# Dispatch phase of a mixture-of-experts kernel: gate applied to transposed tokens, first groups routed first, buffer zeroed in long rows

## The chip, the cores and the metric

The kernel runs on one core of a Trainium2 chip. The metric is the time of one execution in microseconds (us) on the device. Before the change it is 1203.59 us, the median of three runs between 1203.01 and 1204.12. The engines in the text are TensorE (PE, weight loads PEld), VectorE (DVE), ScalarE (ACT), GpSimd (POOL) and SyncE (SP), which here only issues DMAs.

## The reference

The input `x` has 32 sequences (batches) of 128 tokens with 128 features. A first block multiplies each batch by a gate, then a mixture of experts works on the result, then follow a recurrence and two layers of attention and feed-forward. What matters here is the gate and the dispatch to the experts:

```python
h = silu(q_pool @ W1.T + b1)
gate = sigmoid(h @ W2.T + b2)[:, None, :]
# Haar levels, scaled by the gate, put together again; in effect v * (1 + gate)
...
w, idx = _gate(xf, wg)            # softmax, 4 of 8 groups kept, 4 of 32 experts per token
pos = (jnp.cumsum(oh, axis=0) * oh).sum(-1) - 1
keep = pos < cap                  # cap = 640 slots per expert
dest = jnp.where(keep, fe * cap + pos, E * cap)
xe = xp[buf_tok].reshape(E, cap, DIM)     # unused slots hold zeros
z = silu(xf @ sw1) * (xf @ sw3) @ sw2     # shared expert
```

The position of a token in its expert's buffer depends on all tokens before it, so the groups of tokens are routed in order.

## The kernel before

The kernel is four phases with a barrier between them: dispatch, experts, recurrence, trunk. Only the first one, `dispatch_phase` (L202), is touched. Each engine has its own program in it, written out by hand, and semaphores tie them together.

SyncE (L263) issues the small loads, four loads of token rows `xtok` (8 batches each), the shared expert's weights, then five fills of the buffer `xbuf` with zeros (L277), then all weights of the later phases (`r.load`, L193), and at last the indices and weights of each group.

TensorE (L341) transposes the small weights, makes the gate, and multiplies a matrix of ones with diagonal matrices `diag` that VectorE builds from the gate (L357), so that the gate of a batch stands in every partition of `p_b`. VectorE multiplies `xtok` by it (L440) into `x1tok`. TensorE transposes this (L364), ScalarE copies it to `x1T` (L324), and logits are made from `x1T` (L371). All eight groups of four batches pass through this before VectorE begins to route.

VectorE then routes one group after the other (L453 to L527): some 60 small instructions, each behind the last, from the maximum of the logits (L459) over an exponential on ScalarE (L320), the choice of groups and experts, and a count over tokens on TensorE (L392, L393) to the slots `dest` (L526). The shared expert's step for the same group (L398 to L403, L334, L336, L451) lies between.

GpSimd (L290) writes the zeros once into `ds_zero` (L291), and then, group by group, waits for `dest` and issues 16 indirect stores (scatters), each of 128 token rows of 512 bytes into `xbuf` (L301). Scatters of batch b (b below 5) also wait for fill number b. `xbuf` has 640 = 5 x 128 slots per expert; fill number i zeroes slots 128 i to 128 i + 127 of all experts, and a token of batch b can reach no slot beyond those of fill b. The next phase loads `xbuf` after the barrier.

Two kinds of later DMA are spoken of below: `r_xc` (L193, four loads into 32 partitions each) and `tr_t<-tr_ut` (attention, copies within the on-chip memory from and to 32 partitions).

Of the kernel before, what the change touches and what calls it, by code (L numbers as in the profile page):

```python
# [196 lines left out]
NG = 8  # L197
GB = B // NG
J = NG


def dispatch_phase(nc, a, r, xbuf, idx_tm, w_tm, zT):  # L202

    with ExitStack() as ctx:
# [4 lines left out]
        diag = kit.sb("diag", [D, B, D])  # L209
# [35 lines left out]
        p_c = kit.ps("p_c", [128, 2, E, GB])  # L245
        p_s = kit.ps("p_s", [128, 512])

        s_x = [kit.sem(f"xload{q}") for q in range(4)]
        s_small, s_cst, s_sw = kit.sem("small"), kit.sem("cst"), kit.sem("sw")
        s_zero, s_fill = kit.sem("zero"), [kit.sem(f"fill{i}") for i in range(CAP // N)]  # L250
        s_smallT, s_smallc = kit.sem("smallT"), kit.sem("smallc")
        s_h, s_hs, s_g, s_gs = kit.sem("h"), kit.sem("hs"), kit.sem("g"), kit.sem("gs")
        s_diag, s_b, s_x1 = kit.sem("diag"), kit.sem("b"), kit.sem("x1")
# [9 lines left out]
        def _(sp):  # L263
            xv = a["x"].rearrange("b n d -> n b d")
            sp.dma_start(cond[:, :], a["cond_1024"]).then_inc(s_small, 16)
            sp.dma_start(W1[:, :], a["L0_cond_W1"]).then_inc(s_small, 16)
            sp.dma_start(W2[:, :], a["L0_cond_W2"]).then_inc(s_small, 16)
            sp.dma_start(wg[:, :], a["L0_ffn_wg"]).then_inc(s_small, 16)
            sp.dma_start(b1[:, :], a["L0_cond_b1"].rearrange("(d o) -> d o", o=1)).then_inc(s_small, 16)
            sp.dma_start(b2[:, :], a["L0_cond_b2"].rearrange("(d o) -> d o", o=1)).then_inc(s_small, 16)  # L270
            for q in range(4):
                sp.dma_start(xtok[:, 8 * q:8 * q + 8, :], xv[:, 8 * q:8 * q + 8, :]).then_inc(s_x[q], 16)
# [34 lines left out]
        def _(act):  # L307
            act.dma_start(cst[:, :], a["c_route"]).then_inc(s_cst, 16)

            act.wait_ge(s_warm, 1)  # L310
            act.activation(warm[:, 1:2], warm[:, 0:1], ACT.Sigmoid)
            act.wait_ge(s_small, 96)
            act.wait_ge(s_h, 1)
            act.activation(sig[:, :], p_s[:, 0:32], ACT.Sigmoid, bias=b1[:, 0:1]).then_inc(s_sig, 1)
            act.wait_ge(s_g, 1)
# [6 lines left out]
            for j in range(J):  # L322
                act.wait_ge(s_t, j + 1)
                act.activation(x1T[:, 4 * j:4 * j + 4, :], p_t[:, j % 2, :].rearrange("p (b n) -> p b n", b=4),  # L324
                               ACT.Copy).then_inc(s_x1T, 1)
                if j == 2:
                    exp(0)
            for g in range(NG):
                if g >= 1:
                    exp(g)  # L330
                act.wait_ge(s_zh, g + 1)
                if g >= 1:
# [4 lines left out]
                               p_t[:, 0, :].rearrange("p (b n) -> p b n", b=4), ACT.Copy).then_inc(s_zc, 1)  # L337
            act.wait_ge(s_zc, J)

        @block.tensor  # L340
        def _(pe):  # L341
            pe.wait_ge(s_small, 96)
            pe.wait_ge(s_cst, 16)
            pe.transpose(p_s[:, 128:160], cond[:, :], ident[0:B, 0:B])
            pe.transpose(p_s[:, 160:192], wg[:, :], ident[0:E, 0:E])
            pe.transpose(p_s[:, 192:320], W1[:, :], ident)
            pe.transpose(p_s[:, 320:448], W2[:, :], ident).then_inc(s_smallT, 1)
            pe.wait_ge(s_smallc, 4)
            pe.matmul(p_s[:, 0:32], W1T[:, :], condT[:, :], start=True, stop=True).then_inc(s_h, 1)
            pe.wait_ge(s_hs, 1)  # L350
            pe.matmul(p_s[:, 32:64], W2T[:, :], hT[:, :], start=True, stop=True).then_inc(s_g, 1)
            def gates(j):

                pe.wait_ge(s_diag, j + 1)
                if j >= 2:
                    pe.wait_ge(s_x1, j - 1)
# [17 lines left out]
            for j in range(5):  # L374
                gates(j)
# [11 lines left out]
            for g in range(NG):  # L387
# [8 lines left out]
                if g >= 1:  # L396
                    pe.wait_ge(s_zm, g)
# [1619 lines left out]
```

## Time and profile before

| | |
|---|---|
| time, median of 3 | 1203.59 us |
| profiled execution, its own time | 1206.34 us |
| its span, from the first to the last instruction | 1204.6 us |
| TensorE busy in the span | 920.9 us (76%) |
| VectorE busy | 857.8 us (71%) |
| GpSimd busy | 670.0 us (56%) |
| dispatch phase | 0 to 212.9 us |

The profile is one execution of the program, taken by the hardware profiler. A line of a timeline gives start, duration, engine, source line, operation, output<-inputs, and in brackets how long the engine was idle before it and what released it. "q" behind an engine's name means its sequencer, which issues DMAs.

### The profile page before, as it was taken

Reading aid. Unit: us, or ns where it says so; the run is one execution under the profiler, and the core shown is the slowest. Engines: PE = TensorE matmul, PEld = TensorE weight load, DVE = VectorE, ACT = ScalarE, POOL = GpSimd, SP = SyncE. Lnnn points to the kernel's source line nnn. Section 1 sums busy time; section 2 is a strip of 40 time slices with the busy share of each in tenths; the row PEclk is TensorE's granted clock in tenths of the full one; section 3 lists DMA queues with packets and bytes.
Section 4 is the critical chain, followed back from the end, with each engine's and each line's share of the span. In section 5 each row is a group of like instructions: output and inputs, shape, how many; then the busy total and the mean of one; then the engine's idle time right before and its main releaser. Section 6 shows DMA issues by size and latency. Waiting matters only on the chain.

```text
span 1204.6 us, 21098 instructions
## 1 busy us (share of the span) xinstructions
PE 920.9 (76%) x5877; PEld 669.7 (56%) x5937; DVE 857.8 (71%) x2053; ACT 607.4 (50%) x1747; POOL 670.0 (56%) x639
## 2 busy tenths in 40 slices
PE   7332310899936666568999999989989999999897
PEld 5110000899925555435777677655557767776664
DVE  6777730677744444358999999578779999996685
ACT  3312200344402222238888888733468888888332
POOL 1577776344367777446666666413146666664232
PEclk9655655799955555579999999999989999999998
DMA  9971111777622222123222222002022222220001
GB/s 269 258 197 51 50 51 44 190 242 249 213 58 53 51 52 52 36 70 74 69 71 71 71 72 71 2 14 57 1 71 71 71 71 71 69 67 8 10 27 35
DMA packets 107435, 100.31 MB, mean 83 GB/s; under 512 B 29666, under 2 KB 78028, under 8 KB 107340
## 3 DMA queue, kind: packets, MB, share of 16 engines
q1 hardware_dynamic: 99004, 82.18, 25.5%
q0 software_dynamic: 8192, 16.76, 5.0%
q8 instruction: 43, 0.70, 0.3%
q14 instruction: 52, 0.43, 0.1%
q10 hardware_dynamic: 144, 0.25, 0.1%
HBM read 33.94 MB, written 31.65 MB: 54 GB/s over the span
## 4 chain that ended last, share of the span: by engine, by line
PE 39%; issue 7%; DVE 5%; ACT 2%; POOL 2%; SPq 1%; DMA 0%; POOLq 0%; DVEq 0%
PE tr_p_s L1283 5%; PE tr_p_t L1294 5%; PE tr_ring L1322 4%; PE tr_p_o L1310 4%; PE tr_ring L1225 3%; PE tr_ring L1228 2%; PE tr_ring L1226 2%; PE tr_p_s L1279 2%; PE tr_p_o L1462 2%; PE tr_ring L1266 1%; PE tr_ring L1247 1%; SPq L1069 1%; ACT tr_pr L1552 1%; PE tr_ring L1236 1%; PE tr_ring L1267 1%
## 5 line engine op out<-in xcount | busy, mean ns | idle before, releaser
L1552 ACT ACTIVATE tr_pr<-tr_p_s,tr_bias,tr_sc 128x128 f32<-128x128 f32 x512 | 227.1, 459 | 13.1 <-DVE tr_bias L1781 12.9
L1117 POOL TENSOR_TENSOR tr_pr<-tr_pr,tr_rinv 128x512 f32<-128x512 f32 x128 | 132.5, 1041 | 116.5 <-DVE tr_rinv L1789 116.5
L301 POOL DMA_INDIRECT xbuf<-ds_x1tok,ds_dest x128 | 130.6, 1020 | 74.3 <-issue 39.9
L786 POOL DMA_INDIRECT rc_rows<-obuf,r_ix x128 | 123.8, 967 | 48.7 <-issue 38.7
L894 ACT ACTIVATE rc_hr<-rc_p_w,r_bias 128x32 f32<-128x32 f32 x128 | 36.7, 287 | 140.7 <-PE rc_p_w L877 140.7
L1111 POOL TENSOR_TENSOR tr_kT<-tr_kT,tr_t 128x512 f32<-128x512 f32 x64 | 81.6, 1276 | 45.0 <-DMA tr_t<-tr_ut 43.0
L1552 ACT ACTIVATION_READ_ACCUMULATOR tr_pr<-tr_p_s,tr_bias,tr_sc 128x1 f32 x512 | 105.7, 206 | 0.0
L1708 DVE TENSOR_TENSOR tr_ut<-tr_ring,r_tab 128x512 f32<-128x512 f32 x128 | 87.5, 684 | 19.5 <-ACT tr_sq L1513 15.8
L1563 ACT ACTIVATE tr_prT<-tr_p_t 128x512 f32<-128x512 f32 x128 | 77.1, 602 | 46.1 <-PE tr_p_t L1294 45.8
L1111 POOL TENSOR_TENSOR tr_qT<-tr_qT,tr_t 128x512 f32<-128x512 f32 x64 | 87.6, 1378 | 21.4 <-DMA tr_t<-tr_ut 17.5
L1776 DVE TENSOR_REDUCE tr_nm<-tr_p_s 128x4 f32<-128x512 f32 x128 | 81.9, 681 | 23.7 <-PE tr_p_s L1283 23.7
L1513 ACT ACTIVATE tr_sq<-tr_ring 128x512 f32<-128x512 f32 x128 | 76.4, 599 | 37.7 <-PE tr_ring L1228 32.9
L877 PE MATMUL rc_p_w<-rc_hr,r_Wh 128*128 128x32 f32 x254 | 71.1, 374 | 24.8 <-ACT rc_hr L894 24.8
L877 PEld LDWEIGHTS rc_p_w<-rc_hr,r_Wh 128*128 128x128 f32 x254 | 66.2, 321 | 33.6 <-ACT rc_hr L894 33.5
L1294 PE MATMUL tr_p_t<-r_cst,tr_pr 128*128 128x128 f32 x512 | 81.4, 281 | 4.4 <-ACT tr_prT L1563 3.5
L1283 PEld LDWEIGHTS tr_p_s<-tr_kT,tr_qT 64*128 64x128 f32 x1024 | 62.9, 189 | 27.5 <-issue 27.5
L1283 PE MATMUL tr_p_s<-tr_kT,tr_qT 64*128 64x128 f32 x1024 | 75.3, 287 | 0.0
L1310 PE MATMUL tr_p_o<-tr_prT,tr_vt 128*64 128x128 f32 x1024 | 70.0, 279 | 1.4 <-ACT tr_prT L1563 1.4
L1225 PE MATMUL tr_ring<-tr_hh,r_wqkv_high 128*128 128x512 f32 x128 | 60.4, 472 | 13.2 <-DVE tr_kT L1710 5.3
L1294 PEld LDWEIGHTS tr_p_t<-r_cst,tr_pr 128*128 128x128 f32 x512 | 56.6, 140 | 24.6 <-issue 11.9
L1310 PEld LDWEIGHTS tr_p_o<-tr_prT,tr_vt 128*64 128x64 f32 x1024 | 54.6, 136 | 21.4 <-issue 17.2
L1322 PE MATMUL tr_ring<-tr_oT,r_wo 128*128 128x256 f32 x256 | 60.6, 379 | 0.0
(225 smaller groups left out, 2323.3 us busy)
## 6 DMA issues: line engine op xcount, KB each, us to landing
tr_t<-tr_ut SPq DMA_DIRECT2D x512, 64.0 KB, 2.0
xbuf<-ds_zero SPq DMA_DIRECT2D x5, 2048.0 KB, 17.6
ex_xe<-xbuf SPq DMA_DIRECT2D x32, 320.0 KB, 3.1
obuf<-ex_oe SPq DMA_DIRECT2D x32, 320.0 KB, 2.3
ex_we<-in_L_ffn_w SPq DMA_DIRECT2D x96, 64.0 KB, 2.6
ds_xtok<-in_x SPq DMA_DIRECT2D x4, 512.0 KB, 6.1
xbuf<-ds_x1tok,ds_dest POOLq DMA_INDIRECT x128
r_xc<-in_x SPq DMA_DIRECT2D x4, 512.0 KB
```

The costliest lines, as they stand in the source:

```text
L301: pool.indirect_dma_start(xbuf, bass.IndirectOffsetOnAxis(ap=dest[:, b, k:k + 1], axis=0), x1tok[:, b, :], None, bounds_check=SLOTS - 1, o ...
L786: pool.indirect_dma_start(rows[:, u, k, :], None, obuf, bass.IndirectOffsetOnAxis(ap=r.ix[:, c, k:k + 1], axis=0)).then_inc(s_g[u], 16)
L877: pe.matmul(p_w[u % 2][:, B * t:B * t + B], Wh[:, :], prev, start=False, stop=True, skip_group_check=True).then_inc(s_mm, 1)
L1111: pool.tensor_tensor(to, to, t2[:, n % HOPS, :], ALU.add).then_inc(a.add, 1)
L1117: pool.tensor_tensor(pr[:, b % 2, j, :, :], pr[:, b % 2, j, :, :], rinv[:, b % 2, j, :, None].to_broadcast([N, 4, N]), ALU.mult).then_inc( ...
L1225: pe.matmul(to[:, :], r.wqkv_high[:, layer, q:q + 128], high, start=True, stop=False)
L1283: m = pe.matmul(to[j][:, 128 * c:128 * c + 128], qT[rows, g % 2, c, toks], kT[rows, g % 2, c, toks], start=False, stop=True, skip_group_ch ...
L1294: t = pe.transpose(p_t[:, 128 * c:128 * c + 128], pr[:, b % 2, j, c, :], ident)
L1310: m = pe.matmul(p_o[64 * j:64 * j + 64, 128 * c:128 * c + 128], vt[:, g % 2, u, DH * h:DH * h + DH], prT[:, j, c, :], start=True, stop=Tru ...
L1322: m = pe.matmul(to[:, 0:256], r.wo[:, layer, c, :], oT[:, p % 2, c, :, :].rearrange("p b n -> p (b n)"), start=(c == 0), stop=(c == 3))
L1552: e = act.activation(pr[:, b % 2, j, c, :], p_s[half(b, j) % 3][:, 128 * c:128 * c + 128], ACT.Exp, scale=sc8[:, g % 2, u, j, c:c + 1], bi ...
L1708: dve.tensor_tensor(ut[:, n % HOPS, :].rearrange("p (b n) -> p b n", b=4), src, r.tab[:, layer, t + 1, None, :].to_broadcast([128, 4, N]), ...
```

## The change

Only `dispatch_phase` changes.

- The gate is applied after the transposition: TensorE transposes the input `xtok`, VectorE multiplies the transposed tokens in PSUM by the gate, which now is one value per partition and batch, into `x1T`. `diag` and its products are gone. TensorE transposes `x1T` back into `p_b`, and ScalarE copies that to `x1tok`.
- Groups 0 and 1 are routed as soon as their own tokens are there; the gating of later groups is put between the steps of routing. The shared expert's steps all come behind group 3, two for each of the groups 4 to 7.
- Small loads come in another order, one is issued by ScalarE, and their waits are apart. Token loads are five: 4, 4, 8, 8, 8 batches.
- The buffer is zeroed by 20 DMAs in place of 5. Each writes rows of 16 KB (32 slots of one expert) from 32 partitions of `ds_zero`. Token loads stand between the fills.

```diff
+            parts = 4
+            fill_to = xbuf.rearrange("(e i q m) d -> i q e (m d)", e=E, q=parts, m=N // parts)
+            def fill(i):
+                for q in range(parts):
+                    sp.dma_start(fill_to[i, q], zero[E * q:E * q + E, :]).then_inc(s_fill[i], 16)
...
+            tokens(0, 0, 4)
+            tokens(1, 4, 8)
+            sp.wait_ge(s_zero, 1)
+            fill(0)
+            fill(1)
+            tokens(2, 8, 16)
+            fill(2)
+            fill(3)
+            tokens(3, 16, 24)
+            fill(4)
+            tokens(4, 24, 32)
...
-            sp.wait_ge(s_zero, 1)
-            for i in range(CAP // N):
-                sp.dma_start(xbuf.rearrange("(e i n) d -> i n e d", e=E, n=N)[i],
-                             zero[:, :].rearrange("p (e d) -> p e d", d=D)).then_inc(s_fill[i], 16)
...
             for g in range(NG):
+                pool.wait_ge(s_x1, g + 1)
                 pool.wait_ge(s_dest, g + 1)
...
-                        pool.wait_ge(s_fill[b], 16)
+                        pool.wait_ge(s_fill[b], 64)
...
+            def keep_tokens(j):
+                act.wait_ge(s_b, j + 1)
+                act.activation(x1tok[:, 4 * j:4 * j + 4, :], p_b[:, j % 2, :].rearrange("p (b d) -> p b d", b=4),
+                               ACT.Copy).then_inc(s_x1, 1)
...
+            def gated(j):
                 bs = slice(4 * j, 4 * j + 4)
-                dve.tensor_tensor(diag[:, bs, :], ident[:, None, :].to_broadcast([128, 4, 128]),
-                                  g1T[:, bs][:, :, None].to_broadcast([128, 4, 128]), ALU.mult).then_inc(s_diag, 1)
...
+                dve.wait_ge(s_t, j + 1)
+                dve.tensor_tensor(x1T[:, bs, :], p_t[:, j % 2, :].rearrange("p (b n) -> p b n", b=4),
+                                  g1T[:, bs][:, :, None].to_broadcast([128, 4, 128]), ALU.mult).then_inc(s_x1T, 1)
...
+            gated(0)
+            route(0, [1])
+            route(1, [2, 3])
+            route(2, [4, 5])
+            route(3, [6, 7])
+            for g in range(4, NG):
+                shared_expert(2 * (g - 4))
+                route(g, [])
+                shared_expert(2 * (g - 4) + 1)
```

On SyncE, at the start of the program, the row of DMAs was this (a tile's name, then the shape of one DMA and how often it stands):

```order
5 L269 DMA ds_b<-in_L_cond_b 128x1
6 L270 DMA ds_b<-in_L_cond_b 128x1
7 L272 DMA ds_xtok<-in_x 128x8x128 x4
8 L274 DMA ds_sw<-in_L_ffn_sw 128x128 x3
9 L277 DMA xbuf<-ds_zero 128x32x128 x5
10 L193 DMA r_xc<-in_x 32x32x128 x4
```

and is now this:

```order
5 L279 DMA ds_b<-in_L_cond_b 128x1
6 L269 DMA ds_xtok<-in_x 128x4x128 x2
7 L273 DMA xbuf<-ds_zero 32x4096 x8
8 L269 DMA ds_xtok<-in_x 128x8x128
9 L273 DMA xbuf<-ds_zero 32x4096 x8
10 L269 DMA ds_xtok<-in_x 128x8x128
11 L273 DMA xbuf<-ds_zero 32x4096 x4
12 L269 DMA ds_xtok<-in_x 128x8x128
13 L292 DMA ds_sw<-in_L_ffn_sw 128x128 x3
```

The fills moved ahead of three of the token loads and of the shared expert's weights, and the shape of one went from 128 partitions with 32 pieces to 32 partitions with one piece of 4096 numbers.

On VectorE, the way from the gate `ds_g1T` to the routing of group 0 was this:

```order
12 L426 TENSOR_SCALAR ds_g1T<-ds_gateT 128x32
13 L429 TENSOR_TENSOR ds_diag<-r_cst,ds_g1T 128x512 x3
14 L440 TENSOR_TENSOR ds_x1tok<-ds_xtok,ds_p_b 128x512
15 L429 TENSOR_TENSOR ds_diag<-r_cst,ds_g1T 128x512
...
23 L429 TENSOR_TENSOR ds_diag<-r_cst,ds_g1T 128x512
24 L440 TENSOR_TENSOR ds_x1tok<-ds_xtok,ds_p_b 128x512 x3
25 L459 TENSOR_REDUCE ds_r<-ds_p_s 128x4
26 L460 TENSOR_TENSOR ds_sc<-ds_p_s,ds_r 128x128
27 L462 TENSOR_REDUCE ds_r<-ds_sc 128x4
```

and is now this:

```order
12 L478 TENSOR_SCALAR ds_g1T<-ds_gateT 128x32
13 L483 TENSOR_TENSOR ds_x1T<-ds_p_t,ds_g1T 128x512
14 L507 TENSOR_REDUCE ds_r<-ds_p_s 128x4
15 L508 TENSOR_TENSOR ds_sc<-ds_p_s,ds_r 128x128
16 L483 TENSOR_TENSOR ds_x1T<-ds_p_t,ds_g1T 128x512
17 L512 TENSOR_REDUCE ds_r<-ds_sc 128x4
```

Sixteen instructions stood between the gate and the first reduction of routing; now one does, and the gating of the next group follows the subtraction, before the reduction that waits for the exponential.

## Rows read from the trace of the kernel before

**Rows 1.** Table of windows: start:end, length, then each engine's busy us, clock, DMA share, GB/s.

```profile
20.00:30.00 10.00, 10.00 (x84) 9.03 (x82) 8.04 (x32) 4.73 (x8) 0.00 (x0) 1.00 0.98 291
...
64.00:70.00 6.00, 3.85 (x6) 1.31 (x6) 5.58 (x15) 0.00 (x0) 4.78 (x5) 0.50 1.09 370
...
100.00:160.00 60.00, 18.89 (x30) 6.14 (x30) 45.70 (x161) 14.08 (x16) 46.60 (x45) 0.59 0.16 49
160.00:208.00 48.00, 2.08 (x2) 0.50 (x2) 0.81 (x2) 1.02 (x1) 34.46 (x36) 0.50 0.15 48
```

**Rows 2.** Timeline of GpSimd, 0 to 213 us.

```profile
0.74 3.51 POOL L291 MEMSET ds_zero<- 128x4096 f32 x1 [0.29 <-POOLq L2008]
37.10 1.21 POOL L301 DMA_INDIRECT xbuf<-ds_x1tok,ds_dest  x1 [32.85 <-DVE ds_dest L526]
...
57.94 0.97 POOL L301 DMA_INDIRECT xbuf<-ds_x1tok,ds_dest  x1 [0.30 <-issue]
...
208.22 0.97 POOL L301 DMA_INDIRECT xbuf<-ds_x1tok,ds_dest  x1 [0.31 <-issue]
212.92 0.20 POOL L635 MEMSET ex_zero<- 128x128 f32 x1 [3.72 <-POOLq L110]
```

**Rows 3.** The page: a costly group (busy, mean ns | idle, releaser) and two DMA issues.

```profile
L301 POOL DMA_INDIRECT xbuf<-ds_x1tok,ds_dest x128 | 130.6, 1020 | 74.3 <-issue 39.9
...
xbuf<-ds_zero SPq DMA_DIRECT2D x5, 2048.0 KB, 17.6
...
ds_xtok<-in_x SPq DMA_DIRECT2D x4, 512.0 KB, 6.1
```

**Rows 4.** Timeline of all engines, the early chain, 5 to 37 us.

```profile
5.23 0.31 PE L344 MATMUL ds_p_s<-r_cst,r_cond 32*128 32x32 f32 x1 [5.23 <-DMA ds_b<-in_L_cond_b]
...
7.05 0.64 PE L349 MATMUL ds_p_s<-ds_condT,ds_W1T 128*128 128x32 f32 x2 [0.78 <-DVE ds_W2T L419]
...
9.48 0.18 DVE L426 TENSOR_SCALAR ds_g1T<-ds_gateT 128x32 f32<-128x32 f32 x1 [1.05 <-ACT ds_gateT L316]
...
12.55 0.69 DVE L440 TENSOR_TENSOR ds_x1tok<-ds_xtok,ds_p_b 128x512 f32<-128x512 f32 x1 [0.96 <-PE ds_p_b L357]
...
17.14 0.60 PE L364 MATMUL ds_p_t<-r_cst,ds_x1tok 128*128 128x128 f32 x4
...
22.30 0.28 DVE L459 TENSOR_REDUCE ds_r<-ds_p_s 128x4 f32<-128x128 f32 x1
...
23.29 0.29 DVE L462 TENSOR_REDUCE ds_r<-ds_sc 128x4 f32<-128x128 f32 x1 [0.38 <-ACT ds_sc L320]
...
35.89 0.23 DVE L526 TENSOR_SCALAR ds_dest<-ds_destf,r_cst 128x16 int32<-128x16 f32 x1
```

**Rows 5.** Timelines of VectorE and TensorE, groups 1 and 2, 44 to 76 us.

```profile
53.34 0.46 DVE L526 TENSOR_SCALAR ds_dest<-ds_destf,r_cst 128x16 int32<-128x16 f32 x1
...
58.40 0.29 DVE L462 TENSOR_REDUCE ds_r<-ds_sc 128x4 f32<-128x128 f32 x1 [3.70 <-ACT ds_sc L320]
...
68.16 1.91 PE L399 MATMUL ds_p_b<-ds_x1T,ds_sw 128*128 128x512 f32 x2
```

**Rows 6.** DMA view, 49 to 61 us: total, queues (packets, MB, share of 16 engines), issues.

```profile
DMA packets 4234, 2.58 MB, mean 215 GB/s; under 512 B 201, under 2 KB 4090, under 8 KB 4234
...
q1 hardware_dynamic: 3953, 1.99, 88.3%
q0 software_dynamic: 281, 0.59, 25.7%
...
r_xc<-in_x SPq DMA_DIRECT2D x2, 512.0 KB
```

**Rows 7.** DMA view, 560 to 620 us (attention).

```profile
q1 hardware_dynamic: 3120, 4.26, 29.3%
...
tr_t<-tr_ut SPq DMA_DIRECT2D x66, 64.0 KB, 2.0
```

**Rows 8.** DMA view, 12 to 20 us (token loads and the first fill).

```profile
DMA packets 5360, 2.71 MB, mean 338 GB/s; under 512 B 76, under 2 KB 5360, under 8 KB 5360
```

More of the change, by code:

```diff
@@ L337, in _ @@
                                p_t[:, 0, :].rearrange("p (b n) -> p b n", b=4), ACT.Copy).then_inc(s_zc, 1)
+            exp(0)
+            keep_tokens(0)
+            keep_tokens(1)
+            for g in range(1, 4):
+                exp(g)
+                keep_tokens(2 * g)
+                keep_tokens(2 * g + 1)
+            for g in range(4, NG):
+                shared_expert(2 * (g - 4))
+                exp(g)
+                shared_expert(2 * (g - 4) + 1)
             act.wait_ge(s_zc, J)
@@ L369, in logits, with tokens, count @@
                 for i in range(4):
-                    to = p_l[:, 4 * j + i, :] if j > 0 else p_s[:, E * i:E * i + E]
+                    if j == 0:
+                        to = p_s[:, E * i:E * i + E]
+                    elif j == 1:
+                        to = p_c[:, 2, :, :].rearrange("p e b -> p (e b)")[:, E * i:E * i + E]
+                    else:
+                        to = p_l[:, 4 * j + i, :]
                     m = pe.matmul(to, x1T[:, 4 * j + i, :], wgT[:, :], start=True, stop=True)
                 m.then_inc(s_l, 1)
-            for j in range(5):
-                gates(j)
-            tokens_T(0)
-            gates(5)
-            tokens_T(1)
-            logits(0)
-            gates(6)
-            gates(7)
-            for j in range(2, J):
-                tokens_T(j)
-                logits(j - 1)
-            logits(J - 1)
-            pe.wait_ge(s_sw, 48)
-            for g in range(NG):
+            def tokens(j):
+                if j >= 2:
+                    pe.wait_ge(s_x1, j - 1)
+                for i in range(4):
+                    t = pe.transpose(p_b[:, j % 2, 128 * i:128 * i + 128], x1T[:, 4 * j + i, :], ident)
+                t.then_inc(s_b, 1)
+            def count(g):
                 pe.wait_ge(s_M, g + 1)
@@ L394, in _, with shared_expert @@
                           start=True, stop=True).then_inc(s_c, 1)
[L395 to L396 removed]
+            def shared_expert(g):
+                x1 = x1T[:, 4 * g:4 * g + 4, :].rearrange("p b n -> p (b n)")
+                if g == 0:
+                    pe.wait_ge(s_x1, J)
+                else:
                     pe.wait_ge(s_zm, g)
[L398 to L399 removed]
+                pe.matmul(p_b[:, 0, :], sw[:, 0, :], x1, start=True, stop=True)
+                pe.matmul(p_b[:, 1, :], sw[:, 1, :], x1, start=True, stop=True).then_inc(s_zh, 1)
                 pe.wait_ge(s_zm, g + 1)
@@ L403, in _ @@
                 pe.matmul(p_t[:, 0, :], sw[:, 2, :], zh[:, :], start=True, stop=True).then_inc(s_zo, 1)
+            inputs_T(0)
+            inputs_T(1)
+            logits(0)
+            tokens(0)
+            logits(1)
+            tokens(1)
+            count(0)
+            inputs_T(2)
+            inputs_T(3)
+            for g in range(1, 4):
+                count(g)
+                logits(2 * g)
+                tokens(2 * g)
+                logits(2 * g + 1)
+                tokens(2 * g + 1)
+                if g < 3:
+                    inputs_T(2 * g + 2)
+                    inputs_T(2 * g + 3)
+            pe.wait_ge(s_sw, 48)
+            for g in range(4, NG):
+                shared_expert(2 * (g - 4))
+                count(g)
+                shared_expert(2 * (g - 4) + 1)
         @block.vector
```

94 lines of the change are left out of this document (40 added, 54 removed).

## The prediction

> **What bounds the kernel now.** I started with the table of windows, which gives each engine's busy time by stage. From 37 us to 208 us only GpSimd is steadily busy: 46.60 of 60 us in 100:160 and 34.46 of 48 us in 160:208, where VectorE, ScalarE and TensorE have 0.81, 1.02 and 2.08 us left to do [rows 1]. The timeline of GpSimd says what it does: 128 indirect stores (scatters) of token rows into `xbuf`, L301, the first at 37.10, the last at 208.22; I number them from 0 [rows 2]. The page puts them at 1020 ns each, and nearly all their idle time down to "issue" [rows 3]; with the 0.30 us between two of them the whole train, 171.1 us for 127 steps, runs at 1.35 us a step. The next phase starts 4.7 us after the last one [rows 2]. So the dispatch phase lasts as long as: the start of the first scatter, plus any time in which a scatter must wait, plus a train whose length the change does not touch. All 128 scatters remain, with the same rows.
>
> What released the first one? `ds_dest` of group 0, made by VectorE at 35.89 + 0.23 = 36.12; GpSimd follows 0.98 later [rows 4, 2]. The later groups come in time: VectorE has group 1 at 53.80 [rows 5], while scatter 16, its first, starts at 57.94 [rows 2], and it needs less time per group than 16 scatters take.
>
> There is a second condition. Scatters of batch b below 5 wait for the zero fill number b of `xbuf`. Before, five fills of 2048 KB run at 291 GB/s (20:30) [rows 1, 3] and no scatter waits long for them. A gain in the first scatter turns this around: fill 4 is needed by scatter 16.
>
> **The early chain.** Before: TensorE starts at 5.23, when the last small load lands; the gate `ds_g1T` is there at 9.66; then eight products with the diagonals pass over VectorE; routing of group 0 starts at 22.30 and takes 13.82 us to 36.12 [rows 4].
> - Small loads in another order: the hidden layer of the gate no longer waits for four copies but two, and the second bias is issued one DMA of 0.47 us earlier. TensorE's first layer came 1.82 us after its start (7.05 against 5.23) [rows 4]; after, it starts when b2 lands, about 4.75, plus two transposes, about 5.45. From it to the end of `ds_g1T` it took 2.61 us; so 8.06 instead of 9.66: 1.6 us earlier.
> - `diag`, 8 VectorE instructions of 0.68 us, and 8 products for `x1tok` of the same size go. Instead 8 gatings of PSUM (L483 of the new file, 128x512, priced as L440's 0.68 us) make `x1T` directly, and only the first stands before routing. The transposes of the input wait for its landing (issued at about 3.1, and 512 KB took 6.1 us at the median [rows 3], so a half-size load some 4.3) and for the gate's last product: about 7.5. Then 0.60 for four transposes, 0.69 for the gating [rows 4], four logits behind the second four transposes, and some 0.2 between engines each time: routing starts near 9.75.
> - Routing itself: 13.82, plus 0.3 because gating 1 (0.68) fills the wait for the exponential, of which 0.38 was idle. `ds_dest` at 23.9, first scatter possible at 24.85: 12.25 us earlier than 37.10.
> - ScalarE copies `x1tok` back from PSUM behind the exponential (an instruction of the same shape as L440's); GpSimd's new wait for it is met by about 12 us for batch 0, and pairs of groups stay ahead. Cost nothing.
>
> **The fills, which then decide.** All fills stand behind two quarter-size token loads, and two more token loads of 512 KB stand ahead of fill 4. Each fill is now 4 DMAs, each from 32 partitions of `ds_zero` with rows of 16 KB, in place of 128 partitions with rows of 512 bytes. No trace row shows exactly this transfer, so I bound its rate. I write R for everything the DMA engines move while the fills run, scatters included.
> - Above: 128 partitions, rows up to 6 KB, 64:70: 370 GB/s [rows 1].
> - No change: 291 GB/s, what the old fills did [rows 1].
> - Short rows from DRAM into 32 partitions: `r_xc`, which follows the fills. 49:61: 215 GB/s in all, with the engines 88.3% + 25.7% taken, so they were no less busy than in the fills [rows 6]. Below: its own 1.99 MB by its share of 12 us is 188 GB/s.
> - Long rows (2 KB) from 32 partitions of SBUF: `tr_t<-tr_ut` in the attention, 560:620. 4.26 MB at 29.3% of 60 us is 4.26 / (0.293 x 60) = 242 GB/s at a full share [rows 7].
> Loads with 512-byte rows over 128 partitions ran at 338 GB/s (12:20) [rows 8], so with 32 partitions the same piece costs about twice as much once the scatters' 49 GB/s [rows 1] are taken off 215. The two nearest rows share the 32 partitions with the new fill, and one of them has long rows as well; I take their middle, R = 228. The Trainium skill says why, in "SBUF — State Buffer", Door 1 (the DMA port swizzle): partitions 0 to 31 reach only 8 of 16 ports, and 64 reach no more than 32 do; its figures are 189 GB/s at 1 MiB and 218 at most. Rows 6 and 7 agree in kind; by R = 218 the sum below would give +6.5 us, so it speaks against this change more than my value does.
>
> The sum for fill 4:
> - Fills start moving at about 6.4: `ds_zero` is ready at 4.25 [rows 2], 0.52 MB of tokens at 338 GB/s is ahead. Token loads 2 and 3, 1.05 MB: 3.1 us. From the last byte to the scatter: 1.0 landing (estimate) + 0.98 as at the first scatter. Together 11.5.
> - Bytes: 5 fills x 2.097 = 10.49 MB, and 16 scatters x 65.5 KB (128 rows of 512 bytes) = 1.05 MB: 11.54 MB / 228 = 50.6 us.
> - Scatter 16 starts at 62.1. Before it started at 57.94. So +4.2 us, and all behind it moves by as much.
> The break-even is R = 11.54 / (57.94 - 11.5) = 249 GB/s. Fills 1, 2 and 3 also hold scatters, but inside the same sum.
>
> What else could be late: the second token load lands behind fills 0 and 1, about 29, so VectorE stands some 5 us before gating 2; group 1 is then ready near 44, needed at 62. Token load 3 lands near 51, and group 2 is ready near 66, needed at 83. In groups 4 to 7 VectorE does two shared-expert steps per group: 13.8 + 3.7 for the exponential behind a table load [rows 5] + 2 x 0.68 + about 5.5 (two products of 1.91 us [rows 5], a third and ScalarE's step) is 24.4, against 21.5 for GpSimd's 16 scatters. It ends group 7 near 174, GpSimd wants it near 191. Hidden, with 17 us to spare. Everything after the phase is the same code with the same loads.
>
> The profiled execution took 1206.34, with a span of 1204.6; the sum is a difference within its span, which I put on the median of the runs, 1203.59: **1207.8 us**.
>
> **Rivals.**
> - *Long rows run free* (faster). If the narrow source costs nothing, R is 337 or more, fill 4 never holds a scatter, scatter 16 starts at 24.85 + 20.84 = 45.7, and the whole 12.25 us are won: 1191.3. For it: 370 GB/s with long rows; against it: both 32-partition rows. The Trainium skill, "DMA: Bandwidth & Descriptors", section on measured bandwidth, has large transfers at up to 425 GB/s, but over 128 partitions; with that R the result would be the same 1191.3, since the first scatter then binds.
> - *Half-way* (faster). The DMA engines drift apart, so that some read one set of 32 partitions and some another; R = 297, scatter 16 starts at 50.4, -7.5: 1196.1. For it: row 7's 242 GB/s lies above what half of 370 would be; against it: nothing in the order of issue sets them apart.
> - *As slow as `r_xc` alone* (slower). R = 195 gives 70.7, +12.8: 1216.4. For it: scatters read the same side of the memory as the fills do; against it: its rows are short.
> - *VectorE becomes the bound* in groups 4 to 7, where the fills run free: it would have group 7 at 163, GpSimd wants it at 175. An error of over 12 us in my sum for those groups is needed; with 15 us, 3 of the gain go and 1194 is left.
>
> **How the numbers follow.** Narrow fills bind as summed: 0.55; its own range is 1203 to 1211 (R from 250 down to 214, and 1 us either way for the start). Free: 0.27. Half-way: 0.08. Slower still: 0.08. VectorE, or something not seen here: 0.02, counted as slower. The measurement tells about 0.2%, 2.4 us, from no change. Of the forecast's 0.55, 0.37 lies above +2.4 us, 0.17 within and 0.01 below; half-way gives 0.06 faster and 0.02 within. Faster 0.27 + 0.06 + 0.01 = 0.34; same 0.19; slower 0.37 + 0.08 + 0.02 = 0.47. The range goes down to the free case and up to R near 205: 1190.8 to 1213.
>
> **What would show it.** In the profile after: the first scatter near 25 (24 to 27); scatters 4, 8, 12 and 16 with idle time ended by `xbuf<-ds_zero`, scatter 16 near 62; 200 to 245 GB/s through 8 to 60 us. If instead scatter 16 starts near 46 with 300 GB/s or more, the rate was wrong. If the last scatter is not 150 us behind scatter 16, something in the train is.

## The result and the profile after

The change made the kernel a little faster: the median of 12 runs is 1201.78 us (1196.91 to 1205.3), beside 1203.89 us (1203.01 to 1208.75) for 12 runs of the kernel before. The ratio of the times is 0.9955, with a 95% interval of 0.9935 to 0.9974, so about 0.45% or 5.4 us are gained. The size is known only roughly: the two medians lie 2.1 us apart and the two means 3.2, since the runs of the kernel before fall into two groups, eight between 1203.0 and 1204.5 and four between 1207.1 and 1208.8. All of these say faster. The forecast was 1207.8, slower by 4.2. The profiled execution of the changed kernel took 1204.27 us with a span of 1202.5, against 1206.34 and 1204.6.

The timeline of GpSimd after the change, cut to scatters 0, 12, 16 and 127 and the first instruction of the next phase (L301 is now L316):

```profile
25.98 1.21 POOL L316 DMA_INDIRECT xbuf<-ds_x1tok,ds_dest  x1 [21.73 <-issue]
...
45.42 0.97 POOL L316 DMA_INDIRECT xbuf<-ds_x1tok,ds_dest  x1 [3.46 <-DMA xbuf<-ds_zero]
...
56.90 0.97 POOL L316 DMA_INDIRECT xbuf<-ds_x1tok,ds_dest  x1 [6.69 <-DMA xbuf<-ds_zero]
...
202.76 0.97 POOL L316 DMA_INDIRECT xbuf<-ds_x1tok,ds_dest  x1 [0.30 <-issue]
...
207.43 0.20 POOL L694 MEMSET ex_zero<- 128x128 f32 x1 [3.70 <-POOLq L110]
```

Beside [rows 2] three things are to be read here.

- The first scatter starts 11.12 us earlier (37.10 to 25.98), nearly as forecast.
- The fills take it back. Scatters 12 and 16, the first of batches 3 and 4, wait 3.46 and 6.69 us for theirs, and scatter 16 stands at 56.90, only 1.04 us earlier than before. The table of what GpSimd waited for has the same 10.1 us, in two waits:

```profile
POOL xbuf L316 <- issue: 62.0, 124, 21.7
POOL xbuf L316 <- DMA xbuf<-ds_zero: 10.1, 2, 6.7
```

  (engine, line and what it waited for; total us, times, longest)
- From scatter 16 to the last the train takes 145.86 us, where it took 150.28. That gives the other 4.4 us, and the next phase starts 5.49 us earlier (212.92 to 207.43).

The page has the same shortening in the mean of a scatter, 1020 ns before [rows 3] and 990 now. It also shows a fill as four DMAs:

```profile
L316 POOL DMA_INDIRECT xbuf<-ds_x1tok,ds_dest x128 | 126.7, 990 | 72.7 <-issue 62.0
...
xbuf<-ds_zero SPq DMA_DIRECT2D x20, 512.0 KB, 8.9
```

The windows give the rate (columns as in [rows 1]; the last is GB/s of all DMA engines):

```profile
6.00:56.00 50.00, 17.78 (x78) 15.12 (x78) 35.83 (x129) 5.16 (x11) 16.51 (x16) 1.00 0.99 266
10.00:17.00 7.00, 4.70 (x21) 3.89 (x20) 5.55 (x20) 1.45 (x3) 0.00 (x0) 1.00 1.01 279
17.00:25.00 8.00, 0.39 (x2) 0.13 (x2) 7.37 (x29) 0.00 (x0) 0.00 (x0) 1.00 0.98 279
26.00:40.00 14.00, 5.38 (x27) 4.98 (x27) 11.89 (x41) 0.48 (x1) 10.95 (x11) 1.00 0.99 252
```

The DMA share is 0.98 or more in each of these stretches, so the DMA engines count as fully busy, and yet they move only 252 to 279 GB/s. That is neither the 228 of the forecast nor the 337 and more of the free case.

In the profiled pair the span is only 2.1 us shorter, although dispatch ended 5.5 us earlier. The trunk, from its first instruction (at 510.3 before, 505.1 after) to the end, took 697.4 us after and 694.3 before, with the same code. In the eleven profiles of the experiments, none of which touches the trunk, it took between 693.6 and 701.1 us. One execution therefore can't show a gain of this size in its total; the start of the next phase can, and the experiments are read by it. Their total times go with the time of the kernel before that was measured beside them; its median was 1207.93, 1208.91 or 1205.28 us, so totals of different experiments are compared by their ratios.

### The profile page after: what moved, and what is told of

It is laid out like the page before. It is cut to its first block, busy times and chain, and to the rows that moved or that the text cites. A ratio compares the mean times of both kernels' runs of the same rounds, so it can differ in the third digit from the quotient of the medians.

```text
span 1202.5 us, 21187 instructions
## 1 busy us (share of the span) xinstructions
PE 934.0 (78%) x5953; PEld 685.0 (57%) x5953; DVE 855.1 (71%) x2045; ACT 599.7 (50%) x1741; POOL 667.0 (55%) x639
## 4 chain that ended last, share of the span: by engine, by line
PE 40%; issue 7%; DVE 5%; POOL 2%; ACT 2%; SPq 1%; DMA 0%; POOLq 0%; DVEq 0%
PE tr_p_s L1342 5%; PE tr_p_t L1353 5%; PE tr_p_o L1369 5%; PE tr_ring L1381 5%; PE tr_ring L1284 3%; PE tr_ring L1287 2%; PE tr_p_s L1338 2%; PE tr_ring L1285 2%; PE tr_p_o L1521 2%; PE tr_ring L1306 2%; PE tr_ring L1325 1%; SPq L1128 1%; PE tr_ring L1295 1%; PE tr_ring L1326 1%; PE tr_ring L1297 1%
## 5 line engine op out<-in xcount | busy, mean ns | idle before, releaser
L316 POOL DMA_INDIRECT xbuf<-ds_x1tok,ds_dest x128 | 126.7, 990 | 72.7 <-issue 62.0
```

Of the source, the lines that this page charges most:

```text
L316: pool.indirect_dma_start(xbuf, bass.IndirectOffsetOnAxis(ap=dest[:, b, k:k + 1], axis=0), x1tok[:, b, :], None, bounds_check=SLOTS - 1, o ...
```

## The experiments

Two questions: what sets the rate of the fills, and where do the 4.4 us of the train come from? A third came up beside them: why is the first scatter 1.1 us later than summed?

### The rate: which partitions the fills read

**One source.** All four DMAs of a fill read partitions 0 to 31.

```diff
-                    sp.dma_start(fill_to[i, q], zero[E * q:E * q + E, :]).then_inc(s_fill[i], 16)
+                    sp.dma_start(fill_to[i, q], zero[0:E, :]).then_inc(s_fill[i], 16)
```

> All four DMAs of a fill read the same 32 partitions of ds_zero (0 to 31); same bytes, same output. Theory P (the narrow source bounds the fills; what made them faster than forecast is that neighbouring DMAs read from the other half of the partitions, so part of two DMAs runs at once): now nothing can be spread, the rate from 10 to 25 us falls from 279 GB/s to 230 or less, scatter 16 starts at 62 or later (56.90 before this edit), the phase ends 5 us or more later. Theory Q (the number of source partitions does not matter, the long rows cost what the engines or DRAM take for them): 279 GB/s and 57 us stay.

Measured: 1208.44 us (one run; before 1207.93). The next phase starts at 214.54, 7.1 us later than in the changed kernel, as expected. The windows and scatter 16:

```profile
10.00:17.00 7.00, 5.62 (x24) 4.81 (x24) 4.70 (x15) 1.56 (x4) 0.00 (x0) 1.00 0.97 199
17.00:25.00 8.00, 0.40 (x2) 0.13 (x2) 7.41 (x30) 0.00 (x0) 0.00 (x0) 1.00 0.97 200
...
63.93 0.97 POOL L316 DMA_INDIRECT xbuf<-ds_x1tok,ds_dest  x1 [7.31 <-DMA xbuf<-ds_zero]
```

The DMA engines are nearly as busy as before (0.97) and move 200 GB/s. This is the narrow source as I had it in mind, and the Trainium skill's figures for 32 partitions ("SBUF — State Buffer", Door 1: 189 GB/s at 1 MiB, about 218 at most) have it between them. The changed kernel moves 279 with DMAs of the same shape. The same rows from four different sets of 32 partitions must in part have run beside each other.

**Spread source.** Each of the four DMAs reads every fourth partition; 32 rows of 16 KB as before.

```diff
-                    sp.dma_start(fill_to[i, q], zero[E * q:E * q + E, :]).then_inc(s_fill[i], 16)
+                    sp.dma_start(fill_to[i, q], zero[q:128:4, :]).then_inc(s_fill[i], 16)
```

> Each DMA of a fill reads 32 partitions spread over all 128 (every fourth, starting at q) instead of 32 neighbours. Theory P: the source is no longer narrow, the rate goes to 330 GB/s or more, scatter 16 starts at 46 to 50, held only by the train itself, and the time falls 7 to 10 us below the changed kernel, to about 1193. Theory Q: nothing changes, scatter 16 near 57.

Measured: 1195.01 us (4 runs, 1190.06 to 1196.24; before 1207.93), ratio to before 0.989 (0.9858 to 0.9922).

```profile
10.00:17.00 7.00, 4.69 (x21) 3.89 (x20) 5.55 (x20) 1.45 (x3) 0.00 (x0) 1.00 0.94 351
17.00:25.00 8.00, 2.10 (x10) 1.70 (x10) 7.37 (x29) 0.00 (x0) 0.00 (x0) 1.00 1.04 412
26.00:40.00 14.00, 5.67 (x29) 5.67 (x30) 12.90 (x48) 0.82 (x2) 11.03 (x10) 1.00 1.05 358
```

The number of partitions of one DMA, 32, is unchanged; only which ones they are has changed, and the rate goes from 279 to 351 and 412 GB/s. No scatter waits for a fill, scatter 16 starts at 47.77, and the next phase at 198.48. This is what theory P expected (330 or more, scatter 16 at 46 to 50).

**Quarters in another order.** The same four sources as in the change, but read in the order 0, 2, 1, 3. What each DMA writes stays as it is.

```diff
-                    sp.dma_start(fill_to[i, q], zero[E * q:E * q + E, :]).then_inc(s_fill[i], 16)
+                    sp.dma_start(fill_to[i, q], zero[E * (0, 2, 1, 3)[q]:E * (0, 2, 1, 3)[q] + E, :]).then_inc(s_fill[i], 16)
```

> The four DMAs of a fill read the quarters in the order 0, 2, 1, 3, so that two neighbours in the queue always read from different halves of the partitions. Theory P, with engines that run a little apart: more of neighbouring DMAs runs side by side, rate 290 to 330 GB/s, scatter 16 at 48 to 54. Theory P with engines in step: no change. Theory Q: no change, scatter 16 near 57.

Measured: 1191.34 us (one run), with scatter 16 at 47.80, a little better than the expected 48 to 54. The same kernel again, with more runs:

> The kernel with the quarters of a fill in the order 0, 2, 1, 3 again, timed in rounds against the kernel before. In the one look its dispatch phase ended at 198.8 us, 8.6 us before that of the changed kernel and 14.1 before the old one. If nothing gives that back, 1190 to 1192; the trunk phase took 694.3 us in some profiled executions and 697 to 698 in others, so single runs should scatter by 3 us.

Measured: 1193.54 us (6 runs, 1189.69 to 1199.57; before 1208.91), ratio 0.9869 (0.9849 to 0.989). The time is 1.5 us above the expected 1192. The views are of this second run:

```profile
10.00:17.00 7.00, 4.79 (x21) 3.99 (x21) 5.46 (x20) 1.45 (x3) 0.00 (x0) 1.00 1.01 346
17.00:25.00 8.00, 2.36 (x10) 1.70 (x10) 7.37 (x30) 0.00 (x0) 0.00 (x0) 1.00 0.92 317
26.00:40.00 14.00, 5.56 (x28) 5.56 (x29) 12.90 (x48) 0.71 (x2) 11.05 (x10) 1.00 0.99 327
...
47.87 0.97 POOL L316 DMA_INDIRECT xbuf<-ds_x1tok,ds_dest  x1 [0.30 <-issue]
```

Nothing differs but which quarter each DMA reads, and the waits for fills are gone. So the rate isn't a property of one transfer alone: neighbours in the queue that read quarters 0 and 2, or 1 and 3, run beside each other, while 0 and 1, or 2 and 3, hinder each other, since these are the neighbours that only the first or only the second order has. The grouping is that of the Trainium skill, "SBUF — State Buffer", Door 1 (the DMA port swizzle): partitions 0 to 63 reach one half of the ports and 64 to 127 the other. In the order 0, 1, 2, 3 every second change of DMA stays in the same half, in 0, 2, 1, 3 every change within a fill leaves it. The Trainium skill says in "SBUF — State Buffer", under "Can I just issue two DMAs to hit both halves?", that two concurrent DMAs, one at partition 0 and one at partition 64, gained only 6% over one. Here a queue of DMAs that changes between the halves moves 346 GB/s in 10:17, 73% more than one from a single set of 32 (199 GB/s); for this kernel the measurement decides.

**Old form of the fill in the new order of work.** One DMA of 128 partitions with rows of 512 bytes for each fill.

```diff
-                for q in range(parts):
-                    sp.dma_start(fill_to[i, q], zero[E * q:E * q + E, :]).then_inc(s_fill[i], 16)
+                sp.dma_start(xbuf.rearrange("(e i n) d -> i n e d", e=E, n=N)[i],
+                             zero[:, :].rearrange("p (e d) -> p e d", d=D)).then_inc(s_fill[i], 16)
...
-                        pool.wait_ge(s_fill[b], 64)
+                        pool.wait_ge(s_fill[b], 16)
```

> The old form of a fill (one DMA from 128 partitions, rows of 512 bytes) in the new order of the queue. Both theories: 285 GB/s, as the old fills had. My sum with R = 287 gives 11.5 + 40.2 = 51.7 for scatter 16, 5.2 us sooner than the changed kernel, so a time near 1196.5; if long rows were what the gain rests on, it would be slower than the changed kernel.

Measured: 1197.92 us (5 runs, 1197.2 to 1200.6; before 1207.93), ratio 0.9923 (0.9884 to 0.9961).

```profile
10.00:17.00 7.00, 4.69 (x21) 3.88 (x20) 5.56 (x20) 1.45 (x3) 0.00 (x0) 1.00 1.01 292
17.00:25.00 8.00, 1.58 (x8) 1.32 (x9) 7.37 (x29) 0.00 (x0) 0.00 (x0) 1.00 1.04 294
...
50.66 0.97 POOL L316 DMA_INDIRECT xbuf<-ds_x1tok,ds_dest  x1 [3.23 <-DMA xbuf<-ds_zero]
```

Scatter 16 comes at 50.66 (expected 51.7), 6.2 us before the changed kernel's, and the next phase at 202.21. So the new form of the fill is a loss of 5.2 us (207.43 against 202.21), and the rest of the change a gain of 10.7 (212.92 to 202.21).

**New form of the fill alone,** in the kernel before.

```diff
-                sp.dma_start(xbuf.rearrange("(e i n) d -> i n e d", e=E, n=N)[i],
-                             zero[:, :].rearrange("p (e d) -> p e d", d=D)).then_inc(s_fill[i], 16)
+                for q in range(4):
+                    sp.dma_start(xbuf.rearrange("(e i q m) d -> i q e (m d)", e=E, q=4, m=N // 4)[i, q],
+                                 zero[E * q:E * q + E, :]).then_inc(s_fill[i], 16)
...
-                        pool.wait_ge(s_fill[b], 16)
+                        pool.wait_ge(s_fill[b], 64)
```

> The kernel before with only the form of the fills changed (20 DMAs, rows of 16 KB from 32 partitions, at the old place in the queue). Theory P: 10.49 MB at some 270 GB/s, or 200 where the scatters run too, end later than the old fills (about 52 to 55 us, old 51), but scatter 16 needs fill 4 only at 57.94, so scatter 16 stays within 1 us of 58 and the phase ends within 2 us of 212.9. If long rows by themselves were worth anything, the phase would end earlier than 210.

Measured: 1211.23 us (one run; before 1208.91). In 20:30 it moves 253 GB/s, where the old form had 291 [rows 1]. I had thought that the fills had enough lead here to hide this. They don't:

```profile
61.44 1.00 POOL L302 DMA_INDIRECT xbuf<-ds_x1tok,ds_dest  x1 [2.23 <-DMA xbuf<-ds_zero]
```

The expected 58 is missed by over 3 us. Of this, 2.23 less the usual 0.30 is the wait for the fill; the rest is a first scatter that starts 0.6 us later and scatters that take longer on the way. The next phase starts at 215.29, 2.4 us later than before, where at most 2 were expected. This run and the one above both say that the new form alone is slower.

### The train: who lengthens a scatter

A scatter takes 0.97 us, but some take up to 1.57 in the kernel before, and one takes 1.82 in the changed one. Adding up what each of the 111 scatters behind number 16 takes over 0.97 gives 5.86 us before and 1.43 after. What is left of the train is 144.42 and 144.43 us. The whole 4.4 us are therefore in a few long scatters. In the kernel before most of them stand at two places of each group, beside two products of VectorE, `ds_onehot` and `ds_ohpos`: these account for 1.7 and 3.6 of the 5.86 us. VectorE's timeline and GpSimd's, for group 5:

```profile
117.89 0.69 DVE L494 TENSOR_TENSOR ds_onehot<-ds_idxf,r_cst 128x512 f32<-128x512 f32 x1
118.16 1.27 POOL L301 DMA_INDIRECT xbuf<-ds_x1tok,ds_dest  x1 [0.30 <-issue]
...
121.92 1.07 DVE L515 TENSOR_TENSOR ds_ohpos<-ds_onehot,ds_pos 128x512 f32<-128x512 f32 x1
...
122.28 1.56 POOL L301 DMA_INDIRECT xbuf<-ds_x1tok,ds_dest  x1 [0.30 <-issue]
```

The second product ends at 122.99. A normal scatter would have ended at 123.25, this one ends at 123.84, 0.85 after the product. The first pair gives the same: the product ends at 118.58, the scatter at 119.43. In the changed kernel the second product falls otherwise:

```profile
119.53 1.06 DVE L565 TENSOR_TENSOR ds_ohpos<-ds_onehot,ds_pos 128x512 f32<-128x512 f32 x1
...
120.47 0.98 POOL L316 DMA_INDIRECT xbuf<-ds_x1tok,ds_dest  x1 [0.30 <-issue]
```

Here it starts 0.94 us ahead of the scatter and is nearly over when that begins, and the scatter takes 0.98. The longest scatter of all and one beside another kind of instruction, also from the changed kernel:

```profile
59.35 1.07 DVE L565 TENSOR_TENSOR ds_ohpos<-ds_onehot,ds_pos 128x512 f32<-128x512 f32 x1
59.45 1.82 POOL L316 DMA_INDIRECT xbuf<-ds_x1tok,ds_dest  x1 [0.30 <-issue]
...
71.57 1.02 DVE L548 TENSOR_REDUCE ds_maskM<-ds_onehot 128x128 bf16<-128x512 f32 x1
71.83 0.97 POOL L316 DMA_INDIRECT xbuf<-ds_x1tok,ds_dest  x1 [0.30 <-issue]
```

The 1.82 again ends 0.85 after its product, at 61.27. Beside the reduction, which takes as long (1.02 us) but reads one operand, the scatter has its 0.97. In all 13 profiles, 58 scatters start inside this product with over 0.2 us of it left, and each ends 0.85 to 0.86 us after it; 34 start inside the `ds_onehot` product and end 0.84 to 0.85 us after it. None of 46 that start inside the reduction, and none of 35 inside `ds_zh`, a product that reads one of its two operands from PSUM, takes longer than 0.98 us. So it is not every long instruction of VectorE that lengthens a scatter, but these products with both operands in SBUF.

Two theories for the shorter train: the two engines' rhythms have merely come to stand otherwise (a matter of where in the group VectorE is), or the product itself is what hinders, whatever the rhythm. They don't exclude each other. A pause was to try the first.

**A pause on VectorE,** in the kernel before.

```diff
+        pause = kit.sb("pause", [N, 128])
...
                 shared_expert(g)
+                for _ in range(3 * (g % 4)):
+                    v.link(dve.memset(pause[:, :], 0.0))
```

> The kernel before, with VectorE idling behind groups 1, 2, 3 and 5, 6, 7 for 0.6, 1.2 and 1.8 us (3, 6, 9 small memsets, each waited for; their result is not used). Theory V (a scatter that starts while VectorE does a product of two operands in SBUF waits for its end; in the kernel before the groups follow each other in 17.48 us, 13 scatters and two such waits, so that every group is hit at the same place): the steps fall out of this rhythm, scatters 16 to 127 take 146 to 148.5 us in place of 150.3, though VectorE is slower. Rival W (the length of that stretch is set by something else, and the long scatters are chance): 150.3 again, within 0.7.

Measured: 1211.78 us (one run; before 1208.91), train 149.87 us, against the 146 to 148.5 expected. A long scatter stands in every group as before. The expectation failed, but the run does not test the theory of the rhythm, since the pauses did not slow VectorE down. The wait for the exponential behind a group without a pause (the first line) and behind one with it:

```profile
113.28 0.29 DVE L463 TENSOR_REDUCE ds_r<-ds_sc 128x4 f32<-128x128 f32 x1 [3.37 <-ACT ds_sc L321]
...
144.34 1.46 DVE L530 MEMSET ds_pause<- 128x128 f32 x6
...
148.26 0.29 DVE L463 TENSOR_REDUCE ds_r<-ds_sc 128x4 f32<-128x128 f32 x1 [1.81 <-ACT ds_sc L321]
```

The 1.46 us of the pause come out of the 3.37 us in which VectorE waits for ScalarE anyway. From the slots of group 1 to those of group 7 VectorE took 106.2 us, and 106.6 without pauses.

The steady 0.36 us can be worked out from the rows above. The scatter that the first product holds up ends at 119.43; 0.30 later, at 119.73, the next one starts, and in steps of 1.27 the ones at 121.0 and 122.28. The second product follows the first by a fixed piece of VectorE's work and starts at 121.92. Each wait thus sets the scatters' beat by VectorE's, wherever in time VectorE is. No run tries this by itself, and what sets the 0.94 of the changed kernel stays open.

**The product in four parts,** in the kernel before.

```diff
-                v.link(dve.tensor_tensor(ohpos[:, :, :, :], onehot[:, :, :, :],
-                                         pos[:, :, :].rearrange("p e b -> p b e")[:, :, None, :]
-                                         .to_broadcast([N, GB, K, E]), ALU.mult))
+                for u in range(GB):
+                    n = v.add(dve.tensor_tensor(ohpos[:, u:u + 1, :, :], onehot[:, u:u + 1, :, :],
+                                                pos[:, :, :].rearrange("p e b -> p b e")[:, u:u + 1, None, :]
+                                                .to_broadcast([N, 1, K, E]), ALU.mult))
+                v.wait(n)
```

> The kernel before, with VectorE's product for ohpos (L515, 128x512, 1.07 us) cut into four of 128x128. Theory V: a scatter that falls on it waits for at most one quarter, so no scatter is longer than about 1.3 us (1.57 before, once per group) and scatters 16 to 127 take about 3 us less, 147 to 148. Rival W: scatters of 1.57 us stay where the product runs, and 150.3 too.

Measured: 1208.07 us (one run; before 1208.91), train 147.46 us, as expected; the excess over 0.97 is 3.04 us, where it was 5.86. The place of the 1.56 now reads:

```profile
124.61 1.27 DVE L516 TENSOR_TENSOR ds_ohpos<-ds_onehot,ds_pos 128x128 f32<-128x128 f32 x4
...
124.97 1.17 POOL L301 DMA_INDIRECT xbuf<-ds_x1tok,ds_dest  x1 [0.30 <-issue]
```

The product stands as before, 0.36 us ahead of the scatter, and takes even longer in all (1.27). But the scatter gets through between the parts: 1.17. It starts on the seam of the first and the second part; the second runs from 124.91 to 125.28, and the scatter ends at 126.14, again 0.86 us behind it and ahead of what the whole product would give. So it waits for one part, and no longer for the whole product. Of the excess that is left, most is beside `ds_onehot`, which was left whole (three scatters of 1.37 to 1.38), and beside the parts. The Trainium skill has such a rule in "SBUF — State Buffer", section "Who interferes with whom": a VectorE instruction with two SBUF inputs contends with a GpSimd instruction that reads SBUF. The scatter's duration agrees, 1.56 us beside the whole product and 1.17 beside its parts.

**The shared expert's steps behind group 3,** in the kernel before. TensorE, ScalarE and VectorE get these steps where the change has them; the gate, the loads and the fills stay as they were. VectorE's part:

```diff
             for g in range(NG):
+                if g >= 4:
+                    shared_expert(2 * (g - 4))
...
-                shared_expert(g)
+                if g >= 4:
+                    shared_expert(2 * (g - 4) + 1)
```

> The kernel before with one edit: the shared expert's steps stand behind group 3 in program order, as in the changed kernel. Question: from scatter 16 to the last the train took 150.3 us before and 145.9 after, which the forecast had left out. Theory O: the shorter train comes of that order, since it shifts VectorE's products against the scatters. Then the train takes 145.5 to 147.5 us, and the next phase starts at 208.5 to 210.5. Theory N: the order is without effect on it and the train stays at 149.5 to 150.5, the next phase at 212 to 214. The first scatter stays at 37 to 38 in both.

Measured: 1203.57 us (one run; before 1205.28, median of 11). The train took 147.57 us and the next phase started at 210.92, both just above what theory O allowed (147.5 and 210.5) and clear of theory N; the excess is 3.14 us. So 2.7 of the 4.4 us come with this order alone, in one run. With it VectorE's products stand otherwise to the scatters in some of the groups, as here:

```profile
115.86 1.07 DVE L531 TENSOR_TENSOR ds_ohpos<-ds_onehot,ds_pos 128x512 f32<-128x512 f32 x1
...
116.80 0.99 POOL L301 DMA_INDIRECT xbuf<-ds_x1tok,ds_dest  x1 [0.30 <-issue]
```

0.94 us between the two, as in the changed kernel; three other groups of this run still have a scatter of 1.55 to 1.57. The other 1.7 us belong to something else in the change. The earlier start of routing against the scatters is the only candidate I have, and no run tries it apart.

### The start: TensorE ahead of the first scatter

The early chain of the changed kernel, TensorE and VectorE:

```profile
7.11 1.95 PE L388 MATMUL ds_p_t<-r_cst,ds_xtok 128*128 128x128 f32 x8
9.05 1.91 PE L400 MATMUL ds_p_s<-ds_wgT,ds_x1T 128*128 128x32 f32 x8
...
7.71 0.18 DVE L478 TENSOR_SCALAR ds_g1T<-ds_gateT 128x32 f32<-128x32 f32 x1 [1.11 <-ACT ds_gateT L333]
8.31 0.69 DVE L483 TENSOR_TENSOR ds_x1T<-ds_p_t,ds_g1T 128x512 f32<-128x512 f32 x1 [0.42 <-PE ds_p_t L388]
11.00 0.29 DVE L507 TENSOR_REDUCE ds_r<-ds_p_s 128x4 f32<-128x128 f32 x1 [2.00 <-PE ds_p_s L400]
...
24.73 0.23 DVE L576 TENSOR_SCALAR ds_dest<-ds_destf,r_cst 128x16 int32<-128x16 f32 x1
```

Routing starts at 11.00 and not near 9.75, and VectorE stands 2.00 us before it, for TensorE. The logits of a group are four products, which the trace has as eight instructions. They take 1.91 us here. In the kernel before they took 0.98, behind 7 us of dense products with `diag`:

```profile
18.88 0.98 PE L371 MATMUL ds_p_s<-ds_wgT,ds_x1T 128*128 128x32 f32 x8
...
19.69 1.96 PE L357 MATMUL ds_p_b<-ds_diag,r_cst 128*128 128x512 f32 x4
```

The granted clock reads 1.00, its level of 2.4 GHz, for both: in 10:17 above, and in 20:30 of the kernel before [rows 1], whose TensorE is still in the same dense stretch. Where it reads 0.50, the level of 1.2 GHz (64:70 in [rows 1]), an instruction of 512 columns takes 0.96 us (two in 1.91 [rows 5]), and in the dense stretch 0.49 (four in 1.96). The early logits are slower by the same factor of two, as if at the lower level, though the clock of the windows doesn't show it. I tried to give TensorE something to do.

```diff
+            def busy(n):
+                for _ in range(n):
+                    pe.matmul(p_b[:, 0, 0:128], spare[:, :], spare[:, :], start=True, stop=True)
+
+            pe.wait_ge(s_spare, 1)
+            busy(20)
             pe.wait_ge(s_cst, 16)
             pe.wait_ge(s_cond, 16)
             pe.transpose(p_s[:, 128:160], cond[:, :], ident[0:B, 0:B])
+            busy(3)
...
             pe.matmul(p_s[:, 0:32], W1T[:, :], condT[:, :], start=True, stop=True).then_inc(s_h, 1)
+            busy(5)
...
             inputs_T(1)
+            busy(2)
```

> The kernel with the quarters in the order 0, 2, 1, 3, and in addition matmuls on a zeroed spare tile that leave no result: 20 at the start, and a few ahead of TensorE's early waits. Question: the first scatter stood at 25.98 to 26.08 us and not at the 24.85 forecast. Theory S: TensorE's early instructions are slow (1.91 us for the eight products of the logits, where the kernel before had 0.98) because the engine stood idle before them, and that is the missing 1.1 us. Then the eight take about 1.0 us and the first scatter stands at 24.8 to 25.3. Theory T: the time lies on VectorE and on the hand-overs between engines; then the first scatter stays at 25.9 to 26.4 whatever the eight products take. Either way scatter 16 moves with it, to 46.7 or 47.9, and the time is 1191 to 1195.

Measured: 1191.73 us (one run; before 1205.28), the first scatter at 26.00, unchanged. The eight instructions did not become faster either:

```profile
0.99 2.32 PE L372 MATMUL ds_p_b<-ds_spare 128*128 128x128 bf16 x20 [0.99 <-DVE ds_spare L469]
...
9.06 1.91 PE L409 MATMUL ds_p_s<-ds_wgT,ds_x1T 128*128 128x32 f32 x8
```

So these fillers did not do it; and as the logits stayed slow, the run does not tell where the first scatter would be with logits of 0.98 us. What is shown is where the time lies (2.00 us in which VectorE waits for them), not why they take double.

### A faster version

**Quarters 0, 2, 1, 3 and the product in four parts** (both edits as above).

> The changed kernel with the quarters of a fill in the order 0, 2, 1, 3 and the 1.07-us product of VectorE in the routing cut into four. Candidate for the fastest version. In the kernel before, the cut took 2.8 us out of the train. After the change that product meets fewer scatters, so the train goes from 146.1 to 144.5 to 146 us, with no scatter above 1.4 us, against 1.56 for the longest. Expected time 1192 to 1194, ratio to the kernel before 0.985 to 0.988. If the cut costs more on VectorE in the first groups than it gives back, the first scatter stands at 26.3 and the time at 1194 to 1195.

Measured: 1193.82 us (6 runs, 1192.63 to 1195.72; before 1205.28), ratio 0.9902 (0.9883 to 0.9921). The train took 146.33 us, just above the 144.5 to 146 expected, against 146.10 with the quarters alone; the next phase starts at 198.74 and 198.64. The longest scatter is down to 1.38, but with the new order few met that product, and the cut gives nothing more; the first scatter is 0.1 us later. Its time lies within the expected bounds, its ratio misses them. Of the kernels run here, the change with its quarters in the order 0, 2, 1, 3 has the lowest ratio to the kernel before, 0.9869. The intervals of the spread source (0.989) and of this kernel overlap with its own, and the next phase starts within 0.2 us of 198.6 in all three, so they are not told apart.

## Why the forecast was wrong, step by step

Two terms of the sum failed, of like size: the rate R of the fills, and the train, whose change was put at nothing.

- **What bounds.** Right: the start of the first scatter, then the wait for fills 3 and 4, then the train. "A train whose length the change does not touch" was wrong: it became 4.4 us shorter. I had the row that could have told me, the mean of 1020 ns [rows 3] beside the 0.97 us of the single scatters in [rows 2]: 50 ns times 128 is 6.4 us that something puts there, and I didn't ask what. It is the products of VectorE, and the change moves them against the scatters; 2.7 of the 4.4 us come with the new order of the shared expert's steps, and the cause of the rest is open.
- **The early chain.** The gate `ds_g1T` at 7.71 + 0.18 = 7.89, forecast 8.06. Routing from 11.00 to 24.96, that is 13.96 us, forecast 13.82 + 0.3. Its start was 1.25 us later than summed. The gating ends at 9.00, as the sum had it, and from there to routing the sum left 0.75 us, less even than the 0.98 that the logits took behind dense work; they took 1.91. The first scatter is 1.13 us late, mostly by that.
- **The fills.** That they would bind was right, and so was that their new form costs time (5.2 us by the run with the old form). What failed is the term R: 228 was taken. Scatter 16 at 56.90 means 11.54 MB / (56.90 − 11.5) = 254 GB/s in the forecast's own sum, just past the 249 where the sign turns; the windows have 266 over 6:56, with the tokens. I took the middle of two rows in which 32 partitions are read or written ([rows 6, 7]), as if four DMAs with four different sources had to run like one. With one source for all, the sum would nearly have held: scatter 16 at 62.1 forecast, 63.93 measured. The half-way rival named the mechanism, neighbours on different sets of 32, and I gave it 0.08 since "nothing in the order of issue sets them apart". The order of issue does just that: quarters 1 and 2, and 3 and the next 0, are neighbours too.
- **The later groups.** Group 1 was ready at 41.96 (forecast 44), group 2 at 62.55 (66), group 7 at 167.8 (174). All were hidden.
- **The sum.** Forecast for scatter 16: +4.2 us; measured −1.04. Forecast for the train: 0; measured −4.4. Together −5.5, where +4.2 was forecast. The miss is 5.2 us in the fills with the start, and 4.4 us in the train, both the same way. With the train alone right, R = 228 would have given −0.2, no gain; so neither miss by itself explains the result.

## What to carry to other kernels

Ask of DMAs that stand next to each other in a queue which partitions they read, not only how many each reads: five fills in quarters ran at 200, 279 or 346 GB/s (10:17) by the source and the order alone. When a step is freed, look for the next one that was hidden just behind it (here a fill that no scatter waited long for). And when the mean of a repeated instruction lies above its usual duration, look for the instruction on another engine beside the long ones; moving either changes the sum. A pause that is put in as an experiment must first be seen to delay its engine: here it only filled a wait.

## What the runs showed of the hardware

- A queue of DMAs of 512 KB with rows of 16 KB, each from 32 partitions, moved in 10:17: 199 GB/s if all read partitions 0 to 31, 279 with the four sets of 32 in turn, 346 in the order 0, 2, 1, 3, and 351 if each reads every fourth partition.
- The busy DMA share did not follow the rate: it was 0.94 to 1.04 at 200, 279, 292, 351 and 412 GB/s.
- An indirect store of GpSimd takes 0.97 us. One that starts within a 1.07-us product of VectorE with both inputs in SBUF ends 0.85 to 0.86 us after that product, so it takes 1.56 us if it starts 0.36 into it, and 1.82 if it starts 0.10 into it; with the product cut in four it takes 1.17. A reduction of 1.02 us with one input does not lengthen it.
- Matmuls of one shape took 0.12 us or 0.24 us each (0.98 and 1.91 us for eight) at a granted clock that reads 1.00 (2.4 GHz) both times; ahead of the ones at 0.12 us the engine had 7 us of dense products behind it, ahead of the others short pieces between waits. The duration in the row has to be read, since the clock alone doesn't tell.
